# A fused attention and feed-forward layer on 8 cores: value tiles, row tiles, second weights and last groups reordered, token tiles four to seven one weight sooner, rope tables in halves, last transposes inside a product

## The chip, the cores and the metric

The kernel runs as one program on the 8 cores of one Trainium2 chip. Each core computes 1024 of the 8192 tokens; no core exchanges data with another. The time of an execution is that of its slowest core, in microseconds (us) on the device. The profile names the engines PE (TensorE, with PEld for its weight loads), DVE (VectorE), ACT (ScalarE), POOL (GpSimd) and SP (SyncE, which here only issues transfers). "SPq" is SP's sequencer.

## What is computed

The reference, cut to what matters:

```python
x  = hidden_states                               # (4, 2048, 2048)
xn = layernorm(x)
q, k, v = xn@Wq.T+bq, xn@Wk.T+bk, xn@Wv.T+bv     # 16, 8, 8 heads of 128
q, k = rope(q), rope(k)
feat = lambda t: [sin(p), cos(p)]/sqrt(128)      # p = (t/|t|) @ R.T
s = (feat(q) * feat(k) over heads, applied to v) @ Wo.T + bo
h = fwht(silu(xn @ W1.T) * (xn @ W3.T))          # 8192 wide Walsh-Hadamard transform
out = x + s * silu(h @ W2.T)
```

## The kernel before

Everything is written out by hand: each engine has its own program, and semaphores order them. The engines execute their programs in order, so whatever an instruction waits for also holds up all that stands behind it on its engine. There are four stages.

**Attention projections.** `stats` and `normalise` (DVE, with `rstd` on POOL) make 16 token tiles `XN` of 128 rows: tiles 0 to 7 are the attention's tokens, tiles 8 to 15 the feed-forward's. PE transposes a tile in two halves (`fill`, 16 transposes of 128x128), ACT copies them out (`copy_fill`) into `XNTA` (attention) or `XNTF` (feed-forward). A step `gs` of PE is one product of 16 matmuls: `project(u)` for `u` = 0 to 47 (a head's K or Q for 512 tokens; `u` 0 to 7 use the first four tiles, `u` 8 to 15 the other four, so `project(8)` waits for all sixteen copies, semaphore `s_tc`), then `value(v)`, 16 products for V. `ATT_FILL_STEP` says after which step the tiles 4 to 7 are transposed: tile 7 after step 7. Behind `project(u)` stand `norm2(u-1)` and `rotate(u-2)`, three matmuls fed by DVE's `rope_cos` and `rope_sin` with the tables `COS` and `SIN` (1024 columns, 512 of them for one `u`). DVE's `norm_in`, ACT's `root` and DVE's `norm_out` make reciprocal norms for 8 units; SP writes them to memory (`RD`) and reads them back spread over the partitions (`BC`), one row of 512 per unit `y`; `phase(y)`, `turn(y)`, `remain(y)` on DVE and `sine(y)` on ACT use them 13 steps behind.

SP's program issues, in this order: ten tile loads (`load_tile`, 1 MB each; tiles 4 to 7 wait until weight 1, 2, 3, 4 has landed), then for each `y` the `BC` read, behind some of them (`y` = 9, 13, ... 29) a tile load for tiles 10 to 15, and from `y` = 40 on `turn_value(y-40)`. `turn_value(v)` is four small transfers that turn a V tile from `VT` into `VS`; `value_add(v)` on DVE needs one of four `VT` buffers back from it, and the first `mix` matmul needs `turn_value(8)` landed. POOL issues all weight loads (`load`, 1 MB in f32 each, 8 slots of `W`), the tables and constants; `load(5)`, `load(6)`, `load(7)` stand behind `rstd(4)`, `rstd(5)`, `rstd(6)`.

**Scores, mix, output projection.** `scores`, `mix` and `attend_out` follow; the result goes to `SD` in memory.

**First feed-forward matrices.** `product` runs a Strassen-like scheme of seven products per block; `gate` multiplies, `hadamard` and DVE's `butterfly` make the 8192 wide transform. The last 16 butterflies (`HALVES`) are done for the 512 tokens `tc` = 0 and then for `tc` = 1; `down(i)` for `i` = 0 to 3 needs butterfly 8+`i` for `tc` = 0 in its first part, and for `tc` = 1 in a second part of 16 matmuls.

**Second matrix.** 64 weight blocks, in four column groups of 16. DVE's `quad(i)` reads block `i` from its slot of `W`, makes sum and difference into the one buffer `W2P` (after which `s_wl` frees the slot) and four combinations into `W2T[i % 4]` (`s_w2`). PE's `down(i, tt)` multiplies block `i` with token tile `tt`: 4 matmuls, 32 for a block. At a column group's last block each `tt` ends a sum (`s_dn`); then ACT takes the silu (`L981`), DVE's `finish` multiplies by the attention part `SR` (`L1247`) and adds the row `XR` (`L1250`), and SP stores it (`L449`) and then loads the `SR` of four tiles later into the buffer just used (`load_s`, `L416`). The rotation of four `SR` buffers thus puts the loads of the last four tiles behind the stores of the four before.

## Time and profile before

| | us |
|---|---|
| median of 3 runs | 1703.76 (1702.55 to 1927.85) |
| the profiled execution | 1701.96 |
| its slowest core (core 1), first to last instruction | 1700.4 |
| its other cores | 1689.7 to 1699.6 (core 4) |
| PE busy on core 1 | 1648.8 (97%) |
| DVE busy on core 1 | 951.2 (56%) |

The times of the kernel and its profile are read together as follows. The span of core 1 is what the sum of a prediction is made against; 1.6 us lie around it in the same execution. PE is busy for 97% of the span, so what can be gained without less work is in the 51.6 us in which it isn't, and in the stretches in which it runs at the lower of its two clock levels. A row of a timeline gives the start, the time, the engine, the line, the operation, the tiles written and read, the shapes and, in brackets, the idle time of the engine before it and what ended it.

### The profile page before, as it was taken

The page shows a single profiled execution, that of the slowest core. Times are in us where ns is not written, and L with a number is a line of the kernel's source. Part 1 is how long each engine was busy: PE and PEld are TensorE (multiplying, and loading weights), DVE is VectorE, ACT ScalarE, POOL GpSimd, SP SyncE. Part 2 cuts the span into 40 slices and gives each one's busy share as a digit, 9 for nine tenths or more (in the row PEclk, how much of TensorE's full clock was granted, in tenths as well). Part 3 has the DMA queues.
Part 4 walks back from the last instruction along what each step waited for, and adds up shares of the span by engine and source line. Part 5 has one row for each costly group of instructions (what it writes and reads, how often), then busy time and mean ns, then how long its engine had stood idle before and what let it go on. Part 6 is the DMA issues. An engine that isn't in the chain of part 4 may idle for free.

```text
span 1700.4 us, 24160 instructions; the slowest of 8 cores (1689.7 to 1700.4 us)
## 1 busy us (share of the span) xinstructions
PE 1648.8 (97%) x7824; PEld 759.4 (45%) x7824; DVE 951.2 (56%) x1556; ACT 460.9 (27%) x755; POOL 150.0 (9%) x286
## 2 busy tenths in 40 slices
PE   4999997999999999999999999999989999999997
PEld 2444443544444444444444444444434444444443
DVE  4578886542445645755566654766495453533532
ACT  2567771400133333333333333333300000100101
POOL 2111110000000000000000000000011000000000
PEclk9999999999999999999999999999999999999999
DMA  9788878366544445555456444564599494674801
GB/s 220 165 138 183 170 156 154 65 124 110 109 85 85 89 75 96 84 102 98 76 85 119 83 88 79 92 114 76 93 201 176 90 189 74 140 134 77 191 5 62
DMA packets 77689, 193.58 MB, mean 114 GB/s; under 512 B 17616, under 2 KB 26064, under 8 KB 75520
## 3 DMA queue, kind: packets, MB, share of 16 engines
q0 software_dynamic: 36000, 127.42, 45.1%
q1 hardware_dynamic: 41568, 64.62, 14.4%
q8 instruction: 67, 1.10, 0.3%
q14 instruction: 54, 0.44, 0.1%
HBM read 300.69 MB, written 16.61 MB: 187 GB/s over the span
## 4 chain that ended last, share of the span: by engine, by line
PE 91%; DMA 4%; DVE 2%; SPq 1%; issue 1%; ACT 0%; POOL 0%; DVEq 0%; ACTq 0%; POOLq 0%
PE p L774 45%; PE p L806 26%; PE p L583 9%; PE p L721 5%; PE p L675 2%; PE p L735 2%; PE p L599 1%; DMA W<-WKQ 1%; SPq L381 1%; DMA QX<-XATT 1%; DMA XT<-XATT 1%; PE p L613 1%; PE p L620 1%; PE p L621 1%; DMA BC<-RD 0%
## 5 line engine op out<-in xcount | busy, mean ns | idle before, releaser
L774 PE MATMUL p<-XNTF,W 128*128 128x512 bf16 x2040 | 465.9, 379 | 0.0
L806 PE MATMUL p<-W2T,U 128*128 128x512 bf16 x1568 | 366.6, 380 | 4.2 <-DVE W2T L1240 2.5
L774 PEld LDWEIGHTS p<-XNTF,W 128*128 128x128 bf16 x2040 | 199.5, 98 | 240.6
L806 PEld LDWEIGHTS p<-W2T,U 128*128 128x128 bf16 x1568 | 153.6, 98 | 190.8 <-issue 7.0
L774 PE MATMUL p<-XS,W 128*128 128x512 bf16 x1024 | 236.7, 379 | 0.0
L583 PE MATMUL p<-XNTA,W 128*128 128x512 bf16 x768 | 176.9, 384 | 4.0 <-ACT XNTA L848 3.5
L1239 DVE TENSOR_TENSOR W2T<-W2P 128x1024 bf16<-128x1024 bf16 x64 | 44.3, 692 | 196.8 <-PE p L806 195.2
L774 PEld LDWEIGHTS p<-XS,W 128*128 128x128 bf16 x1024 | 100.2, 98 | 120.8
L1184 DVE TENSOR_TENSOR SNX<-SNX,p 128x512 f32<-128x512 f32 x62 | 42.6, 687 | 173.2 <-PE p L774 171.9
L981 ACT ACTIVATE SIL<-p 128x512 bf16<-128x512 f32 x32 | 19.1, 597 | 426.3 <-PE p L806 411.2
L485 POOL DMA_DIRECT2D W<-W x128 | 67.6, 528 | 743.9 <-PE p L774 670.7
L806 PE MATMUL p<-W2T,UF 128*128 128x512 bf16 x480 | 129.7, 379 | 0.0
L583 PEld LDWEIGHTS p<-XNTA,W 128*128 128x128 bf16 x768 | 75.1, 99 | 94.5 <-issue 10.0
L1201 DVE TENSOR_TENSOR U<-SIL,p 128x512 bf16<-128x512 bf16 x64 | 43.8, 685 | 118.7 <-PE p L774 118.7
L1177 DVE TENSOR_TENSOR W<-W 128x1024 bf16<-128x1024 bf16 x160 | 104.1, 683 | 1.8 <-PE p L774 1.0
L913 ACT CAST U<-p 128x512 bf16<-128x512 f32 x128 | 75.1, 587 | 90.3 <-PE p L735 90.3
L1212 DVE TENSOR_TENSOR U<-U 128x1024 bf16<-128x1024 bf16 (+1 forms) x144 | 90.7, 630 | 12.7 <-ACT U L913 4.7
L926 ACT COPY p<-p 128x512 f32<-128x512 f32 x64 | 36.5, 571 | 224.1 <-PE p L774 224.1
L1213 DVE TENSOR_TENSOR U<-U 128x1024 bf16<-128x1024 bf16 (+1 forms) x144 | 89.9, 624 | 0.0
L721 PE MATMUL p<-W,MIXT 128*128 128x512 bf16 x384 | 83.0, 379 | 0.0
L806 PEld LDWEIGHTS p<-W2T,UF 128*128 128x128 bf16 x480 | 47.0, 98 | 56.6
L599 PE MATMUL p<-W,XNTA 128*128 128x512 bf16 x256 | 63.0, 393 | 6.7 <-DVE VT L1068 6.7
(104 smaller groups left out, 1529.0 us busy)
## 6 DMA issues: line engine op xcount, KB each, us to landing
W<-W POOLq DMA_DIRECT2D x128, 512.0 KB, 7.2
W<-W2Q POOLq DMA_DIRECT2D x64, 512.0 KB, 9.0
W<-WKQ POOLq DMA_DIRECT2D x24, 512.0 KB, 9.7
BC<-RD SPq DMA_DIRECT2D x48, 256.0 KB, 7.6
XT<-XFFN SPq DMA_DIRECT2D x8, 1024.0 KB, 9.4
W<-WO POOLq DMA_DIRECT2D x16, 512.0 KB, 9.6
XR<-XFFN SPq DMA_DIRECT2D x32, 256.0 KB, 20.4
OUT<-XR SPq DMA_DIRECT2D x32, 256.0 KB, 4.2
```

The lines of the kernel that those rows point to most:

```text
L485: g.dma_start(wslot(n, 0, 2048), bass.AP(src, j * 128 * 2048, [[2048, 128], [1, 2048]])).then_inc(d_w[slot_of(n)], 16)
L583: ins = t.matmul(P[2 + u % 2][:, :], wslot(n, k * 128, 128), free(XNTA, c * 4 * DM + k * 128, (DM, 4), (1, 128), row=NK * TOK), start=(k = ...
L599: ins = t.matmul(P[2 + gs % 2][:, :], XNTA[:, tt * DM + k * 128:tt * DM + k * 128 + 128], wslot(n, (k % 4) * 512, 512), start=(k == 0), st ...
L721: ins = t.matmul(P[WB[r]][:, :], MIXT[:, m * 1024 + r * 128:m * 1024 + r * 128 + 128], wslot(n, (m % 4) * 512, 512), start=(m == 0), stop= ...
L774: ins = t.matmul(P[b][:, :], w, x_part(p, k), start=(k == 0 and p in (A11B11, S1T1)), stop=(k == 7), skip_group_check=True)
L806: ins = t.matmul(P[DB[tt]][:, :], rows, W2T[i % 4][:, hi * 512:hi * 512 + 512], start=(i % 16 == 0 and hi == 0), stop=(i % 16 == 15 and hi ...
L913: a.copy(u_home(2 * g + h, tc * 512, 512), P[6 + w % 2][:, :]).then_inc(s_he, 1)
L1177: v.tensor_tensor(out, one, two, op=ALU.subtract).then_inc(s_tw, 1)
L1201: v.tensor_tensor(u_home(a, tc * 512, 512), SIL[w % 2][:, :], other[:, :], op=ALU.mult).then_inc(s_gate, 1)
L1212: v.tensor_tensor(U[:, spare * TOK + lo:spare * TOK + lo + size], one, two, op=ALU.add).then_inc(s_bf, 1)
L1213: v.tensor_tensor(two, one, two, op=ALU.subtract).then_inc(s_bf, 1)
L1239: v.tensor_tensor(free(W2T[i % 4], 0, (1024, 2), (1, 512), row=2048), lo, up, op=ALU.add)
```

## The change

- Tiles 4 to 7 are loaded once weight 0, 1, 2, 3 has landed, instead of 1, 2, 3, 4.
- The two rope tables are loaded in two halves of 512 columns, the second behind `rstd(7)` with the late constants; `rope_cos(8)` waits for it.
- Tile 7's transposes stand in the middle of `project(7)`, not behind it; ACT copies them out before `take(7)`.
- The loads of tiles 10 to 15 move from SP to POOL, at steps 19, 23, ... 39, with semaphores of their own.
- `turn_value(v)` stands behind the `BC` read of `y` = 39 + `v`, one earlier.
- The first half of `quad(0)` stands between output sums; `quad(1)` to `quad(3)` stand between the butterflies 9 to 12, no longer behind the last of them.
- The last two weight blocks are multiplied together, tile by tile (8 matmuls for each `tt`), and the eight `SR` tiles of the last column group are loaded ahead, into two slots of `W` that hold no weights any more.

```diff
-ATT_FILL_STEP = {3: 4, 4: 5, 6: 6, 7: 7}
+ATT_FILL_STEP = {3: 4, 4: 5, 6: 6}
...
+    def s_last(tt):
+
+        return wslot(N_W2 + NQUAD - 8 + tt // 4, tt % 4 * 512, 512)
...
         def load_tile(tile):
             b, use = x_buf(tile)
             if 4 <= tile < 8:
-                sp.wait_ge(d_w[tile - 3], 16)
+                sp.wait_ge(d_w[(0, 1, 2, 3)[tile - 4]], 16)
             if tile >= 6:
...
-            if y >= 9 and (y - 9) % 4 == 0 and y < 33:
-                load_tile(10 + (y - 9) // 4)
-            if y >= 40:
-                turn_value(y - 40)
-        for v in range(8, NV):
+            if y >= 39:
+                turn_value(y - 39)
+        for v in range(9, NV):
             turn_value(v)
...
                 sp.wait_ge(s_o, o + 1)
                 sp.dma_start(bass.AP(OUT, tt * 128 * DM + dc * 512, [[DM, 128], [1, 512]]),
                              XR[tt][:, :]).then_inc(d_o[tt], 16)
-                if o + 4 < 32:
+                if o + 4 < 24:
                     load_s(o + 4)
             if dc < 3:
                 for tt in range(8):
                     sp.wait_ge(d_o[tt], 16 * (dc + 1))
                     load_x((dc + 1) * 8 + tt)
+            if dc == 2:
+                sp.wait_ge(s_wl, NQUAD - 6)
+                for tt in range(8):
+                    sp.dma_start(s_last(tt), bass.AP(SD, tt * 128 * DM + 1536, [[DM, 128], [1, 512]])
+                                 ).then_inc(d_sz, 16)
         for tt in range(8):
             sp.wait_ge(d_o[tt], 64)
...
         def rotation_constants():
-            for dst, src in [(COS[:, :], COSD.ap()), (SIN[:, :], SIND.ap()), (BAND[:, :], BANDD.ap()),
-                             (RT[:, :], RTD.ap()), (RTS[:, :], RTSD.ap())]:
+            for dst, src in [(COS[:, 0:512], COSD[:, 0:512]), (SIN[:, 0:512], SIND[:, 0:512]),
+                             (BAND[:, :], BANDD.ap()), (RT[:, :], RTD.ap()), (RTS[:, :], RTSD.ap())]:
                 g.dma_start(dst, src).then_inc(d_rot, 16)
 
         def late_constants():
+            g.dma_start(COS[:, 512:1024], COSD[:, 512:1024]).then_inc(d_rot1, 16)
+            g.dma_start(SIN[:, 512:1024], SIND[:, 512:1024]).then_inc(d_rot1, 16)
             for dst, src in [(MASK[:, :], MASKD.ap()), (H128[:, :], H128D.ap()),
                              (BVB[:, :], bass.AP(BVD, 0, [[0, 128], [1, 1024]]))]:
                 g.dma_start(dst, src).then_inc(d_cst, 16)
...
+            if 19 <= gs < 43 and (gs - 19) % 4 == 0:
+                tile = 10 + (gs - 19) // 4
+                b, use = x_buf(tile)
+                g.wait_ge(s_xn, tile - 1)
+                g.dma_start(XBUF[b][:, :], bass.AP(XFFN, (tile - 8) * 128 * DM, [[DM, 128], [1, DM]])
+                            ).then_inc(d_xp[b], 16)
...
@@ -580,6 +599,9 @@
             if u >= 2:
                 t.wait_ge(s_sq, u - 1)
             for k in range(NK):
+                if u == 7 and k == 8:
+                    fill(7, 0)
+                    fill(7, 1)
                 ins = t.matmul(P[2 + u % 2][:, :], wslot(n, k * 128, 128),
                                free(XNTA, c * 4 * DM + k * 128, (DM, 4), (1, 128), row=NK * TOK),
                                start=(k == 0), stop=(k == NK - 1))
...
-        for i in range(4, NQUAD):
+        for i in range(4, NQUAD - 2):
             dc, sl = divmod(i, 16)
             t.wait_ge(s_w2, i + 1)
...
+        t.wait_ge(s_w2, NQUAD)
+        for tt in range(8):
+            down(NQUAD - 2, tt, range(4))
+            down(NQUAD - 1, tt, range(4)).then_inc(s_dn, 1)
...
+            if gs == 8:
+                copy_fill(7, 0)
+                copy_fill(7, 1)
...
+            if u == 8:
+                v.wait_ge(d_rot1, 32)
...
-        def quad(i):
+        def quad_in(i, op):
+
             n = N_W2 + i
             slot = slot_of(n) * 2048
+            half = 0 if op == ALU.add else 1024
             v.wait_ge(*w_landed(n))
             if i > 0:
                 v.wait_ge(s_w2, i)
             else:
                 v.wait_ge(s_pr, MADE[NPR - 1, 1, A11B11])
-            v.tensor_tensor(W2P[:, 0:1024], W[:, slot:slot + 1024], W[:, slot + 1024:slot + 2048], op=ALU.add)
-            v.tensor_tensor(W2P[:, 1024:2048], W[:, slot:slot + 1024], W[:, slot + 1024:slot + 2048],
-                            op=ALU.subtract).then_inc(s_wl, 1)
+            ins = v.tensor_tensor(W2P[:, half:half + 1024], W[:, slot:slot + 1024], W[:, slot + 1024:slot + 2048],
+                                  op=op)
+            if half:
+                ins.then_inc(s_wl, 1)
+
+        def quad_out(i):
             if i == 3:
                 v.wait_ge(s_pr, MADE[NPR - 1, 1, S3T3])
             elif i < 3:
@@ -1240,14 +1279,24 @@
             v.tensor_tensor(free(W2T[i % 4], 512, (1024, 2), (1, 512), row=2048), lo, up,
                             op=ALU.subtract).then_inc(s_w2, 1)
 
+        def quad(i):
+            quad_in(i, ALU.add)
+            quad_in(i, ALU.subtract)
+            quad_out(i)
+
...
+            if dc < 3:
+                v.wait_ge(d_sr[o % 4], 16 * (o // 4 + 1))
+                s = SR[o % 4][:, :]
+            else:
+                v.wait_ge(d_sz, 128)
+                s = s_last(tt)
...
-        for z in range(2):
-            output_sum(first, 1, 1, z)
+        output_sum(first, 1, 1, 0)
+        quad_in(0, ALU.add)
+        output_sum(first, 1, 1, 1)
+        quad_in(0, ALU.subtract)
         for i, j in HALVES[1:4]:
             butterfly(i, j, (0,))
...
         gate(first, 1, 0)
-        quad(0)
+        quad_out(0)
         butterfly(*HALVES[8], (0,))
         gate(last, 1, 0)
-        for i, j in HALVES[9:]:
+        for i in range(1, 4):
+            butterfly(*HALVES[8 + i], (0,))
+            quad(i)
+        for i, j in HALVES[12:]:
             butterfly(i, j, (0,))
-        for i in range(1, 4):
-            quad(i)
         for i, j in HALVES:
             butterfly(i, j, (1,))
         for i in range(4, NQUAD):
```

What stands on PE around step 7, before: a product is 16 matmuls `L583`, transposes are `L569`; the rows are those of steps 6, 7 and 8.

```order
L583 MATMUL p<-XNTA,W 128x512 x16
L569 MATMUL pt<-IDENTs,XN 128x128 x16
L613 MATMUL p<-SQ,BANDs 128x512
L620 MATMUL p<-QC,RTs 128x512
L621 MATMUL p<-QS,RTSs 128x512
L583 MATMUL p<-XNTA,W 128x512 x16
L569 MATMUL pt<-IDENTs,XN 128x128 x16
L613 MATMUL p<-SQ,BANDs 128x512
L620 MATMUL p<-QC,RTs 128x512
L621 MATMUL p<-QS,RTSs 128x512
L583 MATMUL p<-XNTA,W 128x512 x16
```

The same steps on PE in the changed kernel, where products are `L605` and transposes `L588`.

```order
L605 MATMUL p<-XNTA,W 128x512 x16
L588 MATMUL pt<-IDENTs,XN 128x128 x16
L635 MATMUL p<-SQ,BANDs 128x512
L642 MATMUL p<-QC,RTs 128x512
L643 MATMUL p<-QS,RTSs 128x512
L605 MATMUL p<-XNTA,W 128x512 x8
L588 MATMUL pt<-IDENTs,XN 128x128 x16
L605 MATMUL p<-XNTA,W 128x512 x8
L635 MATMUL p<-SQ,BANDs 128x512
L642 MATMUL p<-QC,RTs 128x512
L643 MATMUL p<-QS,RTSs 128x512
L605 MATMUL p<-XNTA,W 128x512 x16
```

Only the second group of transposes has moved, eight matmuls forward.

What stands on DVE where the second matrix begins, before: from the last two gates on. `L1201` is a gate, `L1212` and `L1213` are a butterfly, `L1226` to `L1240` a `quad`; between the butterfly that ends this piece and `quad(1)` stand six more.

```order
L1201 TENSOR_TENSOR U<-SIL0,p1 128x512
L1226 TENSOR_TENSOR W2P<-W 128x1024
L1227 TENSOR_TENSOR W2P<-W 128x1024
L1239 TENSOR_TENSOR W2T0<-W2P 128x2x512
L1240 TENSOR_TENSOR W2T0<-W2P 128x2x512
L1212 TENSOR_TENSOR U<-U 128x512
L1213 TENSOR_TENSOR U<-U 128x512
L1201 TENSOR_TENSOR U<-SIL1,p3 128x512
L1212 TENSOR_TENSOR U<-U 128x512
L1213 TENSOR_TENSOR U<-U 128x512
```

The same place on DVE in the changed kernel (gate `L1235`, butterfly `L1246` and `L1247`, `quad` `L1262`, `L1278`, `L1279`).

```order
L1235 TENSOR_TENSOR U<-SIL0,p1 128x512
L1278 TENSOR_TENSOR W2T0<-W2P 128x2x512
L1279 TENSOR_TENSOR W2T0<-W2P 128x2x512
L1246 TENSOR_TENSOR U<-U 128x512
L1247 TENSOR_TENSOR U<-U 128x512
L1235 TENSOR_TENSOR U<-SIL1,p3 128x512
L1246 TENSOR_TENSOR U<-U 128x512
L1247 TENSOR_TENSOR U<-U 128x512
L1262 TENSOR_TENSOR W2P<-W 128x1024 x2
L1278 TENSOR_TENSOR W2T1<-W2P 128x2x512
L1279 TENSOR_TENSOR W2T1<-W2P 128x2x512
```

Two of the four operations of `quad(0)` have gone from here to some 19 rows earlier, and `quad(1)` follows the first butterfly behind the last gate.

What SP issues at the very end, before: the stores and `SR` loads of the last column group.

```order
L411 DMA XR<-XFFN 128x512 x8
L449 DMA OUT<-XR 128x512
L416 DMA SR<-SD 128x512
L449 DMA OUT<-XR 128x512
L416 DMA SR<-SD 128x512
```

The same place in the changed kernel.

```order
L455 DMA OUT<-XR 128x512 x4
L417 DMA XR<-XFFN 128x512 x8
L466 DMA W<-SD 128x512 x8
L455 DMA OUT<-XR 128x512 x8
L1388 UNCONDITIONAL_BRANCH
```

No load stands between the last eight stores any more.

## Rows read from the trace of the kernel before

**Rows 1.** Waits of PE on core 1 (in total us, times, longest).

```profile
PE p L599 <- DVE VT L1068: 6.7, 2, 5.1
PE p L651 <- DMA VS<-VT: 3.8, 1, 3.8
...
PE p L806 <- DVE U L1213: 1.6, 1, 1.6
PE p L613 <- ACT SQ L859: 1.3, 1, 1.3
```

**Rows 2.** Busy times by stretch: PE, PEld, DVE, ACT, POOL, PEclk, DMA share, GB/s.

```profile
71.01:76.15 5.14, 5.14 (x17) 1.96 (x17) 0.00 (x0) 0.13 (x1) 0.00 (x0) 0.67 0.01 1
```

**Rows 3.** The same view, of core 0 behind the same wait.

```profile
72.42:76.00 3.58, 3.58 (x17) 1.66 (x18) 0.00 (x0) 0.13 (x1) 0.00 (x0) 1.00 0.07 17
```

**Rows 4.** Timeline of PE, core 1, steps 4, 5 and 8.

```profile
48.99 3.62 PE L583 MATMUL p<-XNTA,W 128*128 128x512 bf16 x16
...
54.72 3.61 PE L583 MATMUL p<-XNTA,W 128*128 128x512 bf16 x16 [0.57 <-DMA W<-WKQ]
...
71.01 5.30 PE L583 MATMUL p<-XNTA,W 128*128 128x512 bf16 x16 [2.05 <-ACT XNTA L848]
```

**Rows 5.** Early transfers: SP's timeline, then the chain of waits (start, us to landing).

```profile
29.00 0.33 SPq L370 DMA_DIRECT2D QX<-XATT  x1
...
44.56 9.92 DMA W<-WKQ
```

**Rows 6.** Waits of PE on core 4.

```profile
PE p L583 <- DMA W<-WKQ: 3.1, 1, 3.1
```

**Rows 7.** Timeline of ACT, core 1, tile 6 copied out.

```profile
63.73 1.93 ACT L848 COPY XNTA<-pt 128x1024 bf16<-128x1024 bf16 x2
```

**Rows 8.** Waits of DVE, core 1, 120 to 250 us.

```profile
DVE BC L1024 <- DMA BC<-RD: 15.6, 9, 4.1
```

**Rows 9.** V tiles: timelines of DVE, then of SP, core 1.

```profile
268.63 0.69 DVE L1024 TENSOR_TENSOR BC<-QK,BC 128x512 f32<-128x512 bf16 x1 [4.51 <-DMA BC<-RD]
...
273.33 0.69 DVE L1068 TENSOR_TENSOR VT<-p,BVB 128x512 bf16<-128x512 f32 x1 [2.55 <-DMA VS<-VT]
...
263.36 3.75 SPq L381 DMA_DIRECT2D VS<-VT  x4
```

**Rows 10.** `turn_value(7)`'s transfers by line (starts, landing); then `turn_value(8)`'s last in the chain.

```profile
L381 SPq DMA_DIRECT2D VS<-VT x4: 547/580/1071, 288.4 to 290.7; - x4
...
DMA to landing us min/median/max: 5.4/6.2/6.9
...
294.33 3.95 DMA VS<-VT
```

**Rows 11.** Timeline of DVE and PE, core 1, where the second matrix begins.

```profile
1231.37 0.69 DVE L1184 TENSOR_TENSOR SNX<-SNX,p 128x512 f32<-128x512 f32 x1 [1.04 <-PE p L774]
1232.32 0.42 DVE L1212 TENSOR_TENSOR U<-U 128x512 bf16<-128x512 bf16 x1 [0.27 <-ACT U L913]
...
1272.53 0.68 DVE L1226 TENSOR_TENSOR W2P<-W 128x1024 bf16<-128x1024 bf16 x1
...
1275.05 0.68 DVE L1240 TENSOR_TENSOR W2T<-W2P 128x1024 bf16<-128x1024 bf16 x1
...
1253.65 21.70 PE L806 MATMUL p<-W2T,U 128*128 128x512 bf16 x93 [2.52 <-DVE W2T L1240]
```

**Rows 12.** The end: timelines of ACT, SP, PE; the chain; the last two stores' landing.

```profile
1685.37 0.60 ACT L981 ACTIVATE SIL<-p 128x512 bf16<-128x512 f32 x1 [99.81 <-PE p L806]
...
1687.50 0.34 SPq L449 DMA_DIRECT2D OUT<-XR  x1
...
1690.88 0.38 PE L806 MATMUL p<-W2T,U 128*128 128x512 bf16 x1
...
1691.49 4.63 DMA SR<-SD
...
DMA to landing us min/median/max: 2.3/2.3/2.3
```

More of the change, by code:

```diff
@@ L153, in sem @@
         return ctx.enter_context(nc.semaphore(name))
-    d_id, d_rot, d_cst, d_cst32, d_bo = sem("d_id"), sem("d_rot"), sem("d_cst"), sem("d_cst32"), sem("d_bo")
+    d_id, d_rot, d_rot1 = sem("d_id"), sem("d_rot"), sem("d_rot1")
+    d_cst, d_cst32, d_bo = sem("d_cst"), sem("d_cst32"), sem("d_bo")
     d_x = [sem(f"d_x{i}") for i in range(6)]
+    d_xp = [sem(f"d_xp{i}") for i in range(2)]
     d_w = [sem(f"d_w{i}") for i in range(RING)]
@@ L162, in build_program @@
     d_sr = [sem(f"d_sr{i}") for i in range(4)]
+    d_sz = sem("d_sz")
     d_o = [sem(f"d_o{i}") for i in range(8)]
@@ L1002, in stats @@
             b, use = x_buf(tile)
-            v.wait_ge(d_x[b], 16 * use)
+            if tile < 10:
+                v.wait_ge(d_x[b], 16 * use)
+            else:
+                v.wait_ge(d_xp[b], 16 * ((tile - 10) // 2 + 1))
             for i in range(4):
```

6 lines of the change are left out of this document (3 added, 3 removed).

## The prediction, as it was made before the changed kernel ran

> **What bounds the kernel now.** I first read the busy shares and the slices of the page: PE is busy for 1648.8 of 1700.4 us, and from about 340 us to the end every slice but one is full. No edit removes matmuls, so the time can only fall by the 51.6 us in which PE isn't busy, and by stretches in which it runs slowly. The list of PE's waits [rows 1] and its timeline then give every gap. Some 23.5 us lie before the first product, where four token tiles are read and normalised; the change touches none of that work. The rest of core 1's gaps: 0.57 before `project(5)` [rows 4], 2.05 before `project(8)` [rows 4], 1.3 at a `norm2` [rows 1], 6.7 in the V products, the longest 5.1 [rows 1], 3.8 at the first `mix` [rows 1], 1.6 and 2.5 where the second matrix begins [rows 1, 11]. Behind PE's last matmul (1690.88 + 0.38 = 1691.26, [rows 12]) come another 9.1 us. The windows show the clock: PE's granted clock was 0.67 over the 5.1 us behind the 2.05 us gap [rows 2], so most of them were at the lower level of 1.2 GHz. A product takes 3.45 us at full clock (3.62 less the overlap of its last matmul, [rows 4]); the one at 71.01 took 5.30 - 0.17 = 5.13, so this fall cost about 1.7. On core 0 the same wait was followed by a clock of 1.00 [rows 3]: a gap of that length is not always followed by a fall.
>
> **Part by part, on core 1.** Each matmul of 512 columns starts 0.216 us after the one before.
>
> *Tile 7's transposes.* Before, they follow `project(7)`, ACT copies for 1.9 us, and `project(8)` waits 2.05 [rows 4]. Now they stand 1.7 us into `project(7)`. ACT's copies of tile 6 end at 65.66 [rows 7], and the second half of tile 7 wants the last of them at about 65.9, so at most some tenths are lost. ACT copies tile 7 by about 67.7 and PE is there at 68.4. The transposes' 0.9 us are spent either way. Gone: 2.05 and the slow clock behind it, 1.7: **3.8**. If the copies are late nevertheless, part of the 2.05 comes back; the bounds are 2.0 and 3.8.
>
> *Tiles 4 to 7 one weight sooner, tables in halves.* The DMA engines are busy throughout here. SP issues tile 4 at 29.00, when weight 1 has landed, and weight 5 lands at 44.56 + 9.92 = 54.48 [rows 5]; between these, weights 2 to 5 and tiles 4 to 7, 8 MB, moved in 25.5 us, 3.2 us each. Weight 0 landed at about 22.2. From there I let SP's queue and POOL's share equally, with 2 us until a new tile starts, and take 0.5 MB off for the table halves. Weights 1 to 5 then land at about 30.8, 35.0, 41.3, 47.6 and 52.7. `project(4)` starts at 48.99 [rows 4], so weight 4 has 1.4 us to spare, and `project(5)` could start at 54.15, so its 0.57 us are gone. `load(5)` isn't held up: `rstd(4)` comes some 2.6 us sooner with tile 4. **0.6**, and up to 3.1 on core 4 [rows 6]. If weight 4 is 2 us later than in my model, 2 us of stall and 1.7 of clock are lost instead. The second table halves are issued near 58 and land by 68 even at the 10 us of the weights here; `rope_cos(8)` wants them at 73. Cost 0, covered by 5 us; past that it would be paid one for one.
>
> *Row tiles to POOL.* DVE waits 15.6 us for `BC` rows between 120 and 250 us [rows 8]. Most of it is hidden, but once it makes `norm_in` and so ACT's `root` late, and PE loses 1.3 [rows 1]. The `BC` read there stands behind a 1 MB tile in SP's queue. On POOL the tile no longer stands ahead of it, and it is issued some us sooner. I take **1.3**, with 0 as the other end. On POOL the added wait (`s_xn`) holds up weight loads and `rstd`; DVE's `normalise` that ends it is done one step before, and weights are issued seven steps (29 us) before their use and land in about 10. The shares themselves don't change. The Trainium skill, "DMA: Bandwidth & Descriptors", section "Issuing engines are not separate DMA queues", says that transfers from all issuing engines interleave on the same 16 DMA engines whichever engine started them. By that rule the `BC` rows share with the tile as before, this term is 0, and the sum is 1.3 smaller; no run here shows yet which holds.
>
> *`turn_value` one earlier.* `value_add(4)` at 273.33 waits for `turn_value(0)`, issued from 263.36 behind the round trip of the last norms [rows 9]. Now these four transfers are issued at about 252, before that round trip, and DVE can add at about 270.8, right behind `phase` at 268.63. That moves one V product 2.6 us forward, but the next ones wait for `BC` rows that keep their places in SP's queue. What decides is when `turn_value(8)` lands, since `mix` waits for it. It takes the place of `turn_value(7)`, whose last transfer was issued at 290.7 and took up to 6.9 us, so landed at 297.5; its own last landed at 294.33 + 3.95 = 298.28 [rows 10]. That alone is 0.7. With one group of transfers less in a full queue, and POOL's weight loads a little sooner, it can be up to 3.3. I take **1.5**. PE still waits some 3 us there and the clock still falls.
>
> *Second weights.* DVE works almost without a gap from 1232.32 to 1275.7 [rows 11], and `down(4)` needs the end of this work, `quad(4)`. The change moves two operations of 0.6 us into the gap of 1.04 before 1231.37 and the 0.27 before 1232.32 [rows 11]; so the chain gets 1.0 shorter and `quad(4)` is ready at about 1274.5 + 0.2. PE starts `down(0)` 1.1 sooner (of the 1.6 in [rows 1]), no longer waits 2.5 for `quad(1)`, and reaches `down(4)` at 1271.6. There it now waits about 2.9. The stall goes from `down(1)` to `down(4)`. In the row of 93 matmuls 21.70 us are 1.5 more than 92 x 0.216 + 0.38 [rows 11], so before, `down(4)` started at 1276.7. The gain is 1276.7 - 1274.4 = 2.3 without a fall of the clock behind the new stall, 0.8 with one. On this core both gaps between 2.0 and 2.6 us were followed by a fall [rows 2, 11]: I take **0.8**, ends 0 and 2.3.
>
> *Last groups, `SR` ahead.* Before, stores and loads alternate; DVE waits for `SR` (issued 1691.49, 4.63 us, [rows 12]), and the last store lands 9.1 us after PE's end. Now PE ends a token tile each 1.7 us, ACT and DVE need 1.2, and only the last is behind PE's end. Silu, product, sum and issue take 2.2 (the group's first silu started at 1685.37, right behind its matmul, and its store was issued at 1687.50, [rows 12]), and the store lands in 2.3: with 0.2 at the end 4.7. **4.4**; if the last store took the 4.6 us of the loads, 2.1. PE waits now for `quad(63)` before block 62, but that was ready 12 us before.
>
> The sum is 3.8 + 0.6 + 1.3 + 1.5 + 0.8 + 4.4 = 12.4, from 1700.4 to 1688.0 on core 1. The time is that of the slowest core, and not every core had core 1's clock falls. On a core like 0 the sum is about 10.7 without the fall and the `norm2` gap, from a lower start. I take 11.4 for the slowest of the new execution: 1701.96 - 11.4 = 1690.6. The median of the runs shown is 1.8 above the profiled execution; taking half of that, the forecast is **1691.5**.
>
> **The rivals.**
>
> *The stalls only move (0.15).* Weights and V give nothing, as in both another wait stands right behind the removed one, and the rule on DMA queues holds. For it: DVE's chain is 1.0 shorter only, and `turn_value(7)` landed 0.7 before `turn_value(8)`. Then 1.5 + 0.8 + 1.3 = 3.6 are missing: 1695.
>
> *The clock stays up (0.12).* No fall behind `down(4)`, and `mix` earlier by 3.3: 1.5 + 1.8 more, 1688. For it: core 0 [rows 3].
>
> *Weights late (0.08).* The tiles take more than half of the engines between 24 and 48 us; `project(4)` waits 2 and falls to the low clock, and the 0.6 isn't gained: 4.3 less, 1696. Against it: weight 2 and 3 came within 9 us in spite of tile 4 being under way.
>
> *The queue rule alone (0.08).* As the forecast, without the 1.3: 1692.8. The rule is the skill's, named above.
>
> *Slower (0.01).* Each of six row tiles on POOL's queue delays the weight behind it by its own 3.2 us and PE waits: 19 us against the 11 gained, 1711. It decides only once the 19 us between a weight's landing and its use are gone, so it is improbable.
>
> *The change does nothing (0.01):* 1703. Only if the clock falls in as many new places.
>
> **How the numbers follow.** The forecast has 0.55. The ends of the terms, added all together, give 2.0 - 3.7 + 0 + 0.7 + 0 + 2.1 = 1.1 and 3.8 + 3.1 + 1.3 + 3.3 + 2.3 + 4.6 = 18.4; not all go the same way, so 8 in 10 lie between a gain of 6.5 and one of 17: 1686.5 to 1697. The cases from 1688 to 1696 lie within. 2% are 34 us, about what a measurement tells from no change; no case comes near, so within 2% has 0.98 and each side 0.01.
>
> **What would show it.** Right: no wait before `project(5)` and `project(8)` and a clock of 1.00 over steps 8 and 9; the first `mix` at about 50.2 - 1.5 us behind the last `norm2`; a wait of about 2.9 us at `down(4)` and none at `down(1)`; 4.7 us between PE's last matmul and the end. Wrong: a wait for `COS` at unit 8, a wait of `project(3)` or `project(4)` for its weight, the 1.3 us gap still there, or the last store landing later than 3 us after its issue.

## The result, and the profile after

The changed kernel takes 1698.71 us (median of 14 executions); the kernel before took 1703.24 in the same job. In some executions of every kernel one half of the cores, or both, ran at a lower granted clock (4 of the 14 here); the medians given are over all executions, the ratios (with 95% intervals) and the means of spans below are over those without it, in which the median here is 1697.18. The ratio is 0.9964 [0.9952, 0.9977], a gain of about 6 us. The forecast was 1691.5 with a range up to 1697.0, so the measured median lies above the range.

The profiled execution took 1691.96 us, close to the best of all (1690.83). Its page and its spans by core:

```profile
span 1690.4 us, 24291 instructions; the slowest of 8 cores (1683.8 to 1690.4 us)
...
PE 1646.9 (97%) x7824; PEld 759.1 (45%) x7824; DVE 952.1 (56%) x1556; ACT 460.8 (27%) x755; POOL 154.3 (9%) x294
```

```profile
core 1: 1688.2 us, clock 0.998
...
core 5: 1683.8 us, clock 0.997
...
core 7: 1690.4 us, clock 0.996
```

Core 1 went from 1700.4 to 1688.2, the 12.2 us that the sum said (12.4). That agreement is partly luck. On core 1 the steps from the first `mix` to `down(5)` took 4.3 us less (985.08 to 980.82), where 0.8 was forecast, and this hides that steps 20 to 36 took 0.7 us more (70.64 to 71.36) instead of 1.3 less, and `project(0)` to `project(5)` 0.2 more instead of 0.6 less. And core 1 is no longer the slowest core. The waits of PE on core 1, to be compared with [rows 1] (in total us, times, longest):

```profile
PE p L621 <- DVE VT L1102: 5.6, 2, 4.0
PE p L673 <- DMA VS<-VT: 3.0, 1, 3.0
PE p L605 <- DMA W<-WKQ: 2.6, 3, 1.6
PE p L828 <- DVE W2T L1279: 2.0, 1, 2.0
PE p L605 <- ACT XNTA L874: 1.7, 1, 1.7
PE p L642 <- DVE QS L1081: 1.5, 1, 1.5
...
PE p L635 <- ACT SQ L885: 0.2, 1, 0.2
```

The 1.3 us at `norm2` (`SQ`) is nearly gone, but a wait for `QS` of 1.5 us has come that core 1 did not have before. The V products still wait 5.6 us, the first `mix` still 3.0. The waits for weights have grown, from 0.57 to 2.6, and both `project(4)` and `project(5)` have one:

```profile
48.37 3.61 PE L605 MATMUL p<-XNTA,W 128*128 128x512 bf16 x16 [0.79 <-DMA W<-WKQ]
...
55.17 3.61 PE L605 MATMUL p<-XNTA,W 128*128 128x512 bf16 x16 [1.65 <-DMA W<-WKQ]
```

The wait before `project(8)` is gone, as PE's timeline shows (start, us); it answers to the last row of [rows 4]:

```profile
67.23 1.89 PE L605 MATMUL p<-XNTA,W 128*128 128x512 bf16 x8
...
69.60 3.62 PE L605 MATMUL p<-XNTA,W 128*128 128x512 bf16 x16
...
73.70 3.62 PE L605 MATMUL p<-XNTA,W 128*128 128x512 bf16 x16
```

The row of 8 is the second half of `project(7)`. `project(8)` and `project(9)` start 4.10 apart, which is 19 matmuls at 0.216, the full rate. Over these steps the window reads a granted clock of 1.00 (before: 0.67, [rows 2]):

```profile
66.33:78.00 11.67, 11.67 (x67) 5.79 (x66) 3.06 (x6) 8.52 (x12) 0.53 (x1) 1.00 0.54 109
```

At the second matrix (compare [rows 11]) the wait has moved from `down(1)` to `down(4)`, and it is 2.04, not 2.9 (the row of 112 and the 16 matmuls ahead of it are `down(0)` to `down(3)`):

```profile
1242.03 24.34 PE L828 MATMUL p<-W2T,U 128*128 128x512 bf16 x112
1268.41 21.96 PE L828 MATMUL p<-W2T,U 128*128 128x512 bf16 x101 [2.04 <-DVE W2T L1279]
```

The end (compare [rows 12]): PE's last matmul, DVE's last sum and, from the list of transfers, the `SR` tiles loaded ahead into `W`. From 1683.38 to the end of the span, 1688.2, are 4.9 us:

```profile
1683.00 0.38 PE L828 MATMUL p<-W2T,U 128*128 128x512 bf16 x1
...
1684.90 0.69 DVE L1299 TENSOR_TENSOR XR<-XR,W 128x512 f32<-128x512 f32 x1 [0.17 <-DVE W L1296]
```

```profile
W<-SD SPq DMA_DIRECT2D x8, 128.0 KB, 2.3
```

### The profile page after: what moved, and what is told of

Its sections match the earlier page's. It is cut to its first block, busy times and chain, and to the rows that moved or that the text cites. A ratio compares the mean times of both kernels' runs of the same rounds, so it can differ in the third digit from the quotient of the medians.

```text
span 1690.4 us, 24291 instructions; the slowest of 8 cores (1683.8 to 1690.4 us)
## 1 busy us (share of the span) xinstructions
PE 1646.9 (97%) x7824; PEld 759.1 (45%) x7824; DVE 952.1 (56%) x1556; ACT 460.8 (27%) x755; POOL 154.3 (9%) x294
## 4 chain that ended last, share of the span: by engine, by line
PE 90%; DMA 5%; DVE 3%; SPq 1%; issue 1%; ACT 0%; POOL 0%; DVEq 0%; ACTq 0%; POOLq 0%
PE p L796 45%; PE p L828 26%; PE p L605 6%; PE p L743 5%; DMA BC<-RD 2%; PE p L697 2%; PE p L757 2%; PE p L621 1%; DMA RD<-NM 1%; SPq L389 1%; DMA W<-WKQ 1%; DVE BN L1037 1%; DMA XT<-XATT 1%; DVE NM L1093 1%; PE pt L588 1%
## 5 line engine op out<-in xcount | busy, mean ns | idle before, releaser
L605 PE MATMUL p<-XNTA,W 128*128 128x512 bf16 x768 | 176.9, 384 | 2.0 <-ACT XNTA L874 1.4
L1278 DVE TENSOR_TENSOR W2T<-W2P 128x1024 bf16<-128x1024 bf16 x64 | 44.3, 692 | 190.9 <-PE p L828 189.1
L605 PEld LDWEIGHTS p<-XNTA,W 128*128 128x128 bf16 x768 | 75.2, 99 | 91.9 <-issue 7.1
L1235 DVE TENSOR_TENSOR U<-SIL,p 128x512 bf16<-128x512 bf16 x64 | 43.9, 685 | 119.1 <-PE p L796 119.0
L1246 DVE TENSOR_TENSOR U<-U 128x1024 bf16<-128x1024 bf16 (+1 forms) x144 | 90.7, 630 | 12.2 <-ACT U L942 4.4
L1247 DVE TENSOR_TENSOR U<-U 128x1024 bf16<-128x1024 bf16 (+1 forms) x144 | 89.9, 624 | 0.0
L1262 DVE TENSOR_TENSOR W2P<-W 128x1024 bf16<-128x1024 bf16 x128 | 82.7, 687 | 6.2 <-DVE W2T L1279 0.5
```

Of the source, the lines that this page charges most:

```text
L605: ins = t.matmul(P[2 + u % 2][:, :], wslot(n, k * 128, 128), free(XNTA, c * 4 * DM + k * 128, (DM, 4), (1, 128), row=NK * TOK), start=(k = ...
L1235: v.tensor_tensor(u_home(a, tc * 512, 512), SIL[w % 2][:, :], other[:, :], op=ALU.mult).then_inc(s_gate, 1)
L1246: v.tensor_tensor(U[:, spare * TOK + lo:spare * TOK + lo + size], one, two, op=ALU.add).then_inc(s_bf, 1)
L1247: v.tensor_tensor(two, one, two, op=ALU.subtract).then_inc(s_bf, 1)
L1262: ins = v.tensor_tensor(W2P[:, half:half + 1024], W[:, slot:slot + 1024], W[:, slot + 1024:slot + 2048], op=op)
L1278: v.tensor_tensor(free(W2T[i % 4], 0, (1024, 2), (1, 512), row=2048), lo, up, op=ALU.add)
```

## The experiments

Twelve kernels ran, in three jobs on three chips, each beside the kernel before (medians 1701.17, 1699.97 and 1700.05). To read them together I took from each trace the distances between the starts of PE's first matmul of certain products, as the mean over the eight cores ("project 0 to 5" is from `project(0)` to `project(5)`):

```
                      tiles   project  project  project  value(0) mix to  PE end  write  core's  ratio to
                      10-15   0 to 5   5 to 9   20 to 36 to mix   down(5) to end  to BC  sd      before
before                SP      25.07    21.49    69.94    51.29    983.00  9.15    5.40   3.1
after                 POOL    23.98    18.25    70.44    51.58    981.22  4.92    7.56   4.1     0.9964
e1_same               POOL    23.19    18.19    70.50    52.56    981.22  4.98    7.23   3.4     0.9950
e12_same_again        POOL    23.28    18.19    69.96    51.39    981.66  5.12    7.48   4.2     0.9963
e2_v_back             POOL    23.09    18.19    70.11    52.07    982.00  4.89    5.65   3.6     0.9955
e3_rows_back          SP      22.98    18.19    69.66    52.44    980.91  5.11    7.73   2.8     0.9932
e5_rows_v_back        SP      23.39    18.19    69.25    52.81    981.85  4.95    5.69   2.7     0.9953
e4_tail_alone         SP      24.45    20.86    69.57    53.38    983.46  4.97    5.51   2.9     0.9974
e11_tail_and_tile7    SP      24.01    18.35    69.37    51.23    982.64  4.85    5.59   2.8     0.9955
e6_quads_back         POOL    23.27    18.19    71.86    51.82    983.06  4.89    7.44   3.5     0.9982
e7_early_back         POOL    23.26    18.26    71.81    52.63            4.97   7.78    3.8     0.9972
e8_value_after_write  SP      22.89    18.19    70.48    49.92    981.43  5.01    5.39   2.4     0.9942
e10_bias_later        SP      23.30    18.19    69.40    49.23    982.14  5.01    3.67   2.4     0.9928
e9_rows_two_later     POOL    23.15    18.19    74.89    52.14    981.01  5.11    7.60   4.2     0.9977
```

"Write to BC" is from SP's write of the last group of norms to the `BC` read behind it. "Core's sd" is the standard deviation of the single cores' spans over the executions of the kernel (28 to 132 spans; those of the kernel before deviate by 2.5 to 3.1 in the three jobs). In e7's profile two cores had a granted clock of 0.91 between 300 and 600 us, so its distance from `mix` to `down(5)` is left out. From `value(0)` to `mix` the profiles of one kernel differ by 1.2 us (52.56 and 51.39), and the kernel before, e4 and e11, which are the same program there, by 2.2 (51.23 to 53.38), so differences under 2 us in this column are read as none.

**e1_same, e12_same_again**: the changed kernel itself. e1 was expected as follows:

> The changed kernel once more, unchanged, as the base of this call's runs. Distances below are means over the 8 cores, read from each core's timeline: S1 from project(20) to project(36), S2 from value(0) to the first mix, S3 from the first mix to down(4), S4 from PE's last matmul to the end. Before: 69.9, 51.3, 975.9, 9.15; the changed kernel's first profile: 70.4, 51.6, 973.6, 4.9. Theory A (what was gained is fixed, and the slowest of 8 cores is set by chance: how often each core's clock falls in the first 300 us): S4 again 4.9 within 0.2, S1 and S2 within 1.5 of the first profile's, slowest core anywhere from 1690 to 1700 with its granted clock at 0.995 or 0.996 where it is long. Theory B (the prediction's last step: the slowest core follows the sum from one profiled execution): slowest core within 2 us of 1690.4 again.

> The changed kernel once more, beside the variants. Theory A (row tiles on POOL make the waits differ from core to core and execution to execution, so the slowest of eight lies further above the mean): single executions between 1690 and 1699, standard deviation over the cores 3.4 to 4.1 us and mean core 1686.5 to 1689, median 1693 to 1698; the variants with the rows out of the way 2.4 to 3.0 us and under 1692. Theory B (the difference between the first two measurements of this kernel is the chip's): deviation and slowest core as in the variants of this job.

Measured: 1693.91, ratio 0.9950 [0.9926, 0.9974], and 1694.46, ratio 0.9963 [0.9945, 0.9981]. Single executions of e1 went from 1689.68 to 1697.44, which is more than the 2 us of its theory B; theory A holds. Those of e12 went from 1689.65 to 1700.75. The spread over its cores is 4.2 us, a little beyond the bounds of theory A; beside it, on the same chip, e10 has 2.4 and e11 2.8. So the wide spread is the kernel's, not the chip's: theory A of e12.

**e2_v_back, e3_rows_back, e5_rows_v_back**: `turn_value` one later again, tiles 10 to 15 on SP again, and both.

```diff
# e2: turn_value back
-            if y >= 39:
-                turn_value(y - 39)
+            if y >= 40:
+                turn_value(y - 40)
# e3: tiles back (and POOL's loads of them removed)
+            if y >= 9 and (y - 9) % 4 == 0 and y < 33:
+                load_tile(10 + (y - 9) // 4)
```

> The changed kernel with turn_value(v) back behind the BC row of y = 40 + v. Prediction's step: S2 is 1.5 us longer than in e1_same (0.7 to 3.3). Rival, from the changed kernel's trace, where the norms' write (RD) took 9.0 us instead of 6.9 on core 1, with turn_value(0)'s transfers landing at 262 between BOB and the V weights: moving turn_value(0) ahead of the write makes the write about 2 us later and gives it all back, so S2 is the same within 0.7, and the stretch from the write to the next BC issue is 2 us shorter on every core than in e1_same.

> The changed kernel with the loads of tiles 10 to 15 back on SP behind the BC rows of y = 9, 13, ... 29. Prediction's step: S1 about 0 to 1.3 us longer than in e1_same. Rival, from the changed kernel's trace, where the tile on POOL is issued before the two BC rows that follow the norms' round trip and DVE then waits 6 us for them (PE 1.5 to 2.0 on four cores near 133 us): S1 about 0.5 us shorter, mean over cores, and no wait of PE near 133 us on any core.

> The changed kernel with two parts undone: tiles 10 to 15 are loaded by SP again, and turn_value(v) stands behind BC read 40+v again. Theory A (both parts cost or give nothing here: rows on POOL cost about 0.6 us on the stage of steps 20 to 36 as seen when the rows alone went back, and turn_value's gain is given back by the slower round trip of the last norms): the mean over the cores of the time from step 20 to 36 is 69.3 to 69.9, the last norms' write to the next BC read takes 5.3 to 5.8 us (7.2 to 7.7 with turn_value ahead), the V products and mix together take 51.5 to 52.5, and the time is 1689 to 1693, ratio 0.993 to 0.996. Theory B (the parts are worth what the prediction said, 1.3 and 1.5): the two stages are 2.8 us longer together and the time is 1695 to 1697.

Measured: 1693.52, ratio 0.9955 [0.9940, 0.9971]; 1690.22, ratio 0.9932 [0.9910, 0.9954]; 1691.62, ratio 0.9953 [0.9937, 0.9970]. Undoing the move of `turn_value` changes nothing beyond the scatter: 52.07 against 52.56, and 52.81 against 52.44 (this last a little above the 51.5 to 52.5 of e5's theory A). So the rival of e2 and theory A of e5 hold, and neither the 1.5 nor the 2.8 us of the prediction's side came. What it does change is the norms' round trip, 5.7 instead of 7.2 to 7.7 us. SP's timeline shows why, first of the changed kernel, core 1:

```profile
249.94 2.56 SPq L389 DMA_DIRECT2D VS<-VT  x4
253.53 0.29 SPq L399 DMA_DIRECT2D RD<-NM  x1
262.54 0.33 SPq L403 DMA_DIRECT2D BC<-RD  x1
```

and then of e5_rows_v_back, core 1:

```profile
248.32 0.29 SPq L399 DMA_DIRECT2D RD<-NM  x1
253.31 0.32 SPq L403 DMA_DIRECT2D BC<-RD  x1
253.84 3.06 SPq L389 DMA_DIRECT2D VS<-VT  x4
```

With the four V transfers just ahead of it, the 16 KB write takes 9.0 us to the next read on this core, without them 5.0. The write itself is not issued later: on the mean core it stands 11.02 us behind the start of `value(0)` in every kernel. The means over the cores separate the two orders without overlap, 7.2 to 7.8 us in the seven kernels with the V transfers ahead of the write and 5.4 to 5.7 in the five with none early. All later `BC` rows stand behind that read in SP's program, and DVE waits for them before it can take the next V products.

The ratios alone don't settle what the tiles' place is worth: the intervals of e3 and e1 overlap, and e5 and e2 are the same. The stage shows it. At full rate `project(20)` to `project(36)` takes 69.19 us, and many cores have just that. Over the seven profiles with the tiles on SP it takes 69.67 us in the mean, over after, e1, e12, e2, e6 and e7, with the tiles on POOL, 70.78; single profiles overlap (69.25 to 70.48 and 69.96 to 71.86), but of the single cores 12 of 56 lose more than 0.5 us there with the tiles on SP, and 33 of 48 with them on POOL. The rival of e3 holds. The waits behind it, for example, are on core 7 of the changed kernel, in the timelines of PE, DVE, SP and POOL:

```profile
132.93 0.38 PE L642 MATMUL p<-QC,RTs 128*128 128x512 bf16 x1 [1.98 <-DVE QS L1081]
```

```profile
130.91 0.69 DVE L1056 TENSOR_TENSOR BC<-QK,BC 128x512 f32<-128x512 bf16 x1 [5.97 <-DMA BC<-RD]
```

```profile
119.98 2.60 SPq L403 DMA_DIRECT2D BC<-RD  x3
```

```profile
117.74 0.53 POOL L538 DMA_DIRECT2D XT<-XFFN  x1 [7.32 <-PE p L605]
118.25 0.54 POOL L498 DMA_DIRECT2D W<-WKQ  x1
```

POOL issues the 1 MB tile and a weight while SP waits for the norms' write; the `BC` rows issued at 119.98 share the DMA engines with both and the first is there only at 130.9. On SP the tile stood behind the first two rows. Waits of this kind (PE for `QC` or `QS`, 120 to 240 us) add up to 0.43 to 1.22 us on the mean core in these six profiles with the tiles on POOL, and to 0 to 0.11 in the seven with the tiles on SP. They hit some cores and not others (0 on core 5 of the changed kernel, 1.98 on core 7). The distance from `project(20)` to `project(36)` differs more from core to core accordingly: its standard deviation over the cores is 1.8 us (root mean square over these six profiles), with the tiles on SP 1.1. That this makes all of the wider spread of the spans was not shown: from `value(0)` to `mix` the cores differ a little more as well, by 1.8 against 1.5.

**e9_rows_two_later**: the tiles on POOL, two steps later.

```diff
-            if 19 <= gs < 43 and (gs - 19) % 4 == 0:
-                tile = 10 + (gs - 19) // 4
+            if 21 <= gs < 45 and (gs - 21) % 4 == 0:
+                tile = 10 + (gs - 21) // 4
```

> The changed kernel with the loads of tiles 10 to 15 still on POOL, but two steps later (21, 25, ... 41), so that each is issued behind the BC rows that follow the norms' round trip and no longer ahead of them. Theory A (the tile in flight ahead of those rows is what makes PE wait for QS in every profile with the tiles on POOL, 0.45 to 1.22 us on the mean core, and 0 to 0.11 with them on SP): these waits go to below 0.15, the mean time from step 20 to 36 is 69.3 to 70.0, the spread over the cores narrows, and the slowest core takes 1689 to 1692. Theory B (it is POOL's own order, the weights behind the waits for XN or for the tile, that makes DVE late, whichever step): the waits for QS stay at 0.5 or more, stage 70.3 to 71.8, 1692 to 1695.

Measured: 1696.86, ratio 0.9977 [0.9968, 0.9987]. The interval overlaps that of e12 beside it, but the mean core's span is 1.6 us longer (1688.6 against 1687.0), so it is no better than the changed kernel. The waits for `QS` fell to 0.28, between the bounds of the two theories, and a larger wait of 3.5 us per core came for `SQ`, which neither theory had. On core 5 it can be followed back, from PE to ACT, to DVE, to the landing of a `BC` row (from the chain of waits: start, us) and to POOL:

```profile
187.04 0.59 PE L635 MATMUL p<-SQ,BANDs 128*128 128x512 bf16 x1 [5.08 <-ACT SQ L885]
```

```profile
181.48 1.28 ACT L905 ACT_TABLE_LOAD   x1 [2.61 <-DVE NM L1088]
```

```profile
175.69 0.69 DVE L1056 TENSOR_TENSOR BC<-QK,BC 128x512 f32<-128x512 bf16 x1 [5.86 <-DMA BC<-RD]
```

```profile
164.12 11.40 DMA BC<-RD
```

```profile
161.23 0.59 POOL L538 DMA_DIRECT2D XT<-XFFN  x1
161.82 0.53 POOL L498 DMA_DIRECT2D W<-WKQ  x1
```

The tile and a weight are issued 2 to 3 us ahead of a `BC` row, which lands only after 11.4 us. DVE waits for it and comes late to `norm_in`, ACT waits for `norm_in` with its `root` (`L905` to `L907`), and the `SQ` that stands behind `root` on ACT is late for PE. The round trip of the norms behind it is long as well, 9.5 us:

```profile
187.23 0.29 SPq L399 DMA_DIRECT2D RD<-NM  x1
196.73 1.14 SPq L403 DMA_DIRECT2D BC<-RD  x2
```

So it isn't one bad step: at both places tried, a tile on POOL came ahead of `BC` rows. That the tile is what delays the row was read from the trace; the weight beside it was not moved by itself.

**e8_value_after_write, e10_bias_later**: tiles on SP; `turn_value(0)` issued between the write and its wait; in e10 also the output bias `BOB` loaded at step 62 instead of 50.

```diff
                 sp.dma_start(RD[b, :, :], NM[0:8, :]).then_inc(d_rd, 16)
+                if y == 40:
+                    turn_value(0)
                 sp.wait_ge(d_rd, 16 * b + 16)
...
-            if gs == 50:
+            if gs == 62:
                 g.wait_ge(s_tr, 32)
                 g.dma_start(BOB[:, :], bass.AP(BOD, 0, [[0, 128], [1, DM]])).then_inc(d_bo, 16)
```

> Tiles 10 to 15 on SP again, and turn_value(0) issued between the write of the last norms and their read, in the time in which SP waits for the write to land, no longer ahead of the write; turn_value(1) and on stand one earlier as in the changed kernel. Theory A (turn_value(0) ahead of the write in the same queues is what delays it): the write to the next BC read takes 5.3 to 5.8 us again (7.6 in the changed kernel), but turn_value's own transfers now stand ahead of that BC read, so the row lands 3 to 5 us behind its issue; V products and mix together take 50.5 to 51.3 us on the mean core against 51.3 to 52.6, and the time is 1688 to 1691. Theory B (the write is slow because of the weight and constant loads that are under way then, whatever SP issues): the write still takes 7 to 8 us, nothing is gained against the run with the rows alone put back, 1690 to 1692.

> The run with turn_value(0) behind the write of the norms and tiles on SP, and in addition POOL loads the output bias (1 MB spread over the partitions, issued at step 50, 1.8 us ahead of that write) only at step 62. Theory A (this load shares the DMA engines with the norms' round trip and the first V tiles): write to next BC read 4.0 to 4.8 us instead of 5.4, V products and mix together 1 to 2.5 us shorter than 49.9, 1686.5 to 1689. Theory B (the V tiles' own transfers are the limit from there on, and the same bytes now move while PE waits for the first mix): the same sum, with the time going to the wait for mix, 1688.5 to 1690.5.

Measured: 1689.66, ratio 0.9942 [0.9927, 0.9957], and 1689.07, ratio 0.9928 [0.9912, 0.9943]. e8 keeps the early V transfers and has the short round trip (5.39), as its theory A said: `value(0)` to `mix` takes 49.92, 2.5 us less than in e3, which has the tiles on SP and the V transfers ahead of the write, and 1.3 less than in the lowest of the twelve profiles other than e8 and e10 (51.23). In the executions the mean core of e8 is 1.4 us shorter than that of e5 in the same job (1684.3 and 1685.7). e10 has a round trip of 3.67, shorter than its theory A wanted. Its `value(0)` to `mix` is 0.7 less than e8's, which is within the scatter, and its time lies in the range of theory B, so what the moved load is worth in time stays open. The profile lists `BOB` with 512 KB, what is written; the expectation's 1 MB is what is read for it, in f32. SP's timeline of e10, core 1:

```profile
248.72 0.29 SPq L399 DMA_DIRECT2D RD<-NM  x1
249.20 2.85 SPq L389 DMA_DIRECT2D VS<-VT  x4
252.20 0.46 SPq L405 DMA_DIRECT2D BC<-RD  x1
```

and POOL's in e8, where the load that e10 moved stands 1.8 us ahead of the write at 254.60:

```profile
252.80 0.54 POOL L540 DMA_DIRECT2D BOB<-BO  x1
```

e10 has the lowest ratio and the lowest median of the study. The intervals of e3, e8 and e10 overlap, so their order isn't settled; that of e10 ends at 0.9943, just below where e12's, the changed kernel on the same chip, begins (0.9945).

**e4_tail_alone, e11_tail_and_tile7**: the kernel before with the last groups alone, then with tile 7's place as well.

```diff
# both: the two last weight blocks together, SR ahead (as in the change)
# e11 also:
-ATT_FILL_STEP = {3: 4, 4: 5, 6: 6, 7: 7}
+ATT_FILL_STEP = {3: 4, 4: 5, 6: 6}
+                if u == 7 and k == 8:
+                    fill(7, 0)
+                    fill(7, 1)
```

> The kernel before with only the last two weight blocks taken together and the last eight SR tiles loaded ahead. If this part's gain stands alone: S4 4.9 instead of 9.15, everything ahead of it as before, total 4.2 us below the kernel before, ratio 0.9975 within 0.0015. Rival: the SR loads ahead share the queue with the XR rows of the last column group and PE waits for quad(63), and something of it comes back before PE's end: less than 3 us in total.

> The kernel before with two parts alone: the last groups with SR ahead, and tile 7's transposes in the middle of project(7). Theory A (tile 7's place alone gives the whole of the gain from project(5) to project(9)): this stage takes 18.2 us on the mean core against 20.9 to 21.5 without it, and from project(0) to project(5) nothing changes against before (24.4 to 25.1, while the kernels with the halved tables show 23.1 to 24.0): 1693 to 1694. Theory B (tiles and tables ahead are needed for it): the transposes wait for XN inside the product, and less than 2 us are gained, 1695 to 1696.

Measured: 1696.65, ratio 0.9974 [0.9962, 0.9986], and 1694.58, ratio 0.9955 [0.9939, 0.9972]. The end is 4.2 us shorter with the first part, and e4's ratio is the one expected for that alone; `project(5)` to `project(9)` goes to 18.35 from 20.86 and 21.49 with the second, so tile 7's place alone gives that gain. What e11's theory A said of `project(0)` to `project(5)`, 24.4 to 25.1, was missed with 24.01.

**e6_quads_back, e7_early_back**: the order of the second weights undone; tiles 4 to 7 behind weights 1 to 4 again, tables still in halves.

```diff
# e6
+        quad(0)
+        butterfly(*HALVES[8], (0,))
...
+        for i in range(1, 4):
+            quad(i)
# e7
-                sp.wait_ge(d_w[(0, 1, 2, 3)[tile - 4]], 16)
+                sp.wait_ge(d_w[tile - 3], 16)
```

> The changed kernel with the order of the second weights undone: quad(0) in one piece behind the last gate but one, quad(1) to quad(3) behind butterfly 15. Theory A (the prediction's: the stall only goes from down(1) to down(4), with 0.8 to 1.2 gained): first down(0) about 1.6 us later, down(1) 2.7 later behind a wait of 2.5, down(4) without a wait, together 1.0 to 1.6 us more on the mean core from mix to down(5), 1694 to 1695 for the slowest core. Theory B (the falls of the clock behind down(4) that three cores showed belong to the new place of the stall and take all of the gain back): the same stages are equal within 0.3 us, 1693 to 1694. If low-clock stretches come at either place alike, A holds.

> The changed kernel with tiles 4 to 7 loaded once weights 1, 2, 3, 4 have landed again; the tables stay in halves. Theory A (the tiles' earlier start is what shortened the waits of project(4) and project(5)): the mean time from project(0) to project(5) is 24.6 to 25.1 (24.0 in the changed kernel, 25.1 before) with waits for a weight of up to 3 us at project(5), and the time is 0.5 to 1 us longer, 1693.5 to 1695. Theory B (the halved tables give it, the order of the tiles nothing): the time from project(0) to project(5) stays at 23.2 to 24.0, and the time is that of the changed kernel, 1691 to 1694. The step from project(5) to project(9) should be 18.2 either way, if tile 7's place alone gives it; tiles 6 and 7 may come too late for the middle of project(7), which would show as a wait for DVE's XN inside it.

Measured: 1699.35, ratio 0.9982 [0.9970, 0.9994], and 1696.52, ratio 0.9972 [0.9958, 0.9987]. e6 has the stall at `down(1)` again (PE, core 1; its `down(0)` waits too):

```profile
1238.49 1.89 PE L828 MATMUL p<-W2T,U 128*128 128x512 bf16 x8 [1.64 <-DVE U L1247]
...
1247.66 37.67 PE L828 MATMUL p<-W2T,U 128*128 128x512 bf16 x167 [2.53 <-DVE W2T L1279]
```

`mix` to `down(5)` is 983.1 in the four profiles with the old order (983.00, 983.06, 983.46, 982.64) and 981.5 in the nine with the new: 1.5 us, theory A. Its time missed theory A's 1694 to 1695; some more of e6's loss lies in the stage with the tiles on POOL, 71.86, which its edit doesn't touch. e7 takes 23.26 us from `project(0)` to `project(5)`, as do the kernels with the early tiles, which is theory B; its median is above the range of both theories, but its interval overlaps those of the changed kernel's three measurements. Undoing the early tiles costs nothing there, and since e11 without halved tables takes 24.01, the tables are what is left as the cause; they weren't tried alone.

## Why the prediction was wrong, point by point

The forecast had two steps. The sum gave 1690.6 for a profiled execution, which took 1691.96: 1.4 us off. The median was put at 0.9 above that; it was 6.7 above (1698.71; 5.2 with the 1697.18). Of the miss of 7.2 us most is thus in the step from one execution to the median, and in the row tiles that widened the spread.

- **Tile 7's transposes: right.** Predicted 3.8 on core 1, with ends 2.0 and 3.8. There the stage went from 22.08 to 18.54; e11 shows 2.5 to 3.1 for the mean core. In the kernel before five cores had the fall of the clock behind this wait (22.08 us) and three did not (20.4 to 20.8).
- **Tiles one weight sooner: the sum was low and its reason wrong.** 0.6 was forecast from the tiles' earlier start. The mean gain from `project(0)` to `project(5)` is 24.5 - 23.25 = 1.3 between the three kernels without halved tables and the eleven with them, and e7 shows that the earlier start gives none of it. On core 1 of the changed kernel both waits were there, 0.8 before `project(4)` and 1.65 before `project(5)`, against the statement that no wait would stand before `project(5)`.
- **Row tiles to POOL: this step failed.** "On POOL the tile no longer stands ahead of it": it stood ahead of other rows. And the 1.3 us were no gain for the other cores: in the kernel before PE waited for this `SQ` on core 1 (1.3) and core 0 (0.3) and on none of the other six. Instead of a gain of 1.3 the stage lost about 1.1 us on the mean core (70.78 against 69.67). Beside that the spread over the cores rose: the span of the slowest core lies 5.7 us above the mean of the eight in 51 executions of the seven kernels with the tiles on POOL, and 3.8 in 72 of the seven with them on SP, the kernel before among them: another 2.0. The loss and the wider spread make some 3 us, and with the 1.3 not gained 4.4 against the forecast. The Trainium skill, "DMA: Bandwidth & Descriptors", section "Issuing engines are not separate DMA queues", says that transfers of all issuing engines interleave on the same 16 DMA engines. The traces agree: moving a tile to another issuing engine moved its start against the `BC` rows, and did not keep it out of their way (the first row landed 10.9 us behind its issue beside it). The rival built on this rule had the term at 0; it didn't have the loss.
- **`turn_value` one earlier: failed.** Forecast 1.5, measured 0.1 (52.16 in the five profiles without it, 52.08 in the seven that have it ahead of the write), less than the scatter. The prediction counted as good that the transfers are "issued at about 252, before that round trip". This delays the round trip by about 2 us. Issued behind the write, the same early transfers take 2.5 us off the stage against e3, and in the executions 1.4 us off the mean core against e5 (e8), so this delay is what takes the gain back.
- **Second weights: right, and low.** Forecast 0.8 with ends 0 and 2.3, measured 1.5 on the mean core. The stall moved to `down(4)` as said. The forecast's own sum is loose by 0.3: it has `quad(4)` ready at 1274.5 + 0.2 and then reckons with 1274.4. On core 1 the clock did not fall behind the new stall (1.00 over the next 6.6 us), on cores 4, 5 and 6 it did and cost 1.7 us; on core 5 it came behind a wait of 2.07 (0.77 over the next 7.4 us, then 1.00):

```profile
1262.61:1270.00 7.39, 7.39 (x27) 3.05 (x28) 6.87 (x11) 0.00 (x0) 1.06 (x3) 0.77 1.00 233
1270.00:1278.00 8.00, 8.00 (x39) 3.61 (x38) 4.74 (x8) 0.00 (x0) 1.58 (x3) 1.00 0.99 201
```

- **Last groups: right.** Forecast 4.4, measured 4.2 (9.15 to between 4.85 and 5.12). The 4.7 us behind the last matmul measured 4.9.
- **From core 1 to the time: failed.** "I take 11.4 for the slowest core" rested on one execution, in which core 1 had the lowest granted clock of all (0.993, the others 0.995 to 0.997). The 10.7 for "a core like 0" leaves out the fall alone; without the `norm2` gap too, as the sentence says, it is 12.4 - 1.7 - 1.3 = 9.4. The mean core gained 9.1 in the profiled executions (1695.5 to 1686.4) and 8.5 and 7.7 in the two jobs that timed both kernels core by core (1695.2 to 1686.7, 1694.7 to 1687.0). The terms on the mean core sum to 2.9 + 1.3 - 1.1 + 0.1 + 1.5 + 4.2 = 8.9. The slowest core gained less than the mean one, as the spread was wider.

Still open: why the mean core of the changed kernel was 1688.7 in its first job and 1686.7 and 1687.0 in the later ones. No profile of the slower executions exists.

## What to carry to other kernels

A small transfer whose landing a whole chain waits for (here the 16 KB write of the norms) is worth protecting: in these runs its round trip was about 2 us shorter with the other small transfers behind it in time, and 1.7 shorter with a 512 KB load moved away from it, though that load was issued by another engine. An issue that doesn't depend on the round trip fits between the write and its wait, where the issuing engine is idle. And where eight cores must all finish, look at the spread over the cores too: the row tiles on POOL cost 1.1 us on the mean core and some 3 on the slowest, and the sum made on the one slowest core of one profile (12.4) overstated what the mean core gained (7.7 to 9.1). Before a wait on that core goes into the sum, look whether the other cores have it.

## What the runs showed that I had not expected

The round trip of the same 16 KB write and the read behind it takes 1.6 us when little else moves (SP's timeline, changed kernel, core 1, first group):

```profile
80.57 0.35 SPq L399 DMA_DIRECT2D RD<-NM  x1
82.18 1.29 SPq L403 DMA_DIRECT2D BC<-RD  x3
```

The last group's takes 3.5 us on core 1 of e10, 5.0 on that of e5, and 9.0 in the changed kernel, with four 32 KB transfers and the load of `BOB` ahead of it. Two of these steps were tried one by one, as means over the cores: the V transfers ahead of the write cost about 2 us (e3 against e5, 7.73 and 5.69), the load of `BOB` 1.7 (e8 against e10, 5.39 and 3.67). What lies between 1.6 and 3.7 was not tried.
